# A product of a convolution moved from VectorE to GpSimd, a maximum read one tap later, and two rounding passes put side by side

## The chip, the cores and the metric

The kernel runs on the 8 cores of one Trainium2 chip. Every core runs the same program on its own half of one of four sequences, without talking to the others. The metric is the device time of the slowest core, in microseconds (us). A profiled execution also gives each core's span, from its first to its last instruction. Engine names as the profile writes them: PE is TensorE, DVE is VectorE, ACT is ScalarE, POOL is GpSimd, SP is SyncE.

## What is computed

The input x is 4 x 1024 x 256, float32. After a layer norm over the last axis (xn), two branches are added to x:

```
conv  = depthwise causal convolution of xn over tokens, 4 taps, + bias
xc    = silu(conv)
delta = softplus(xc Wd' + bd);  B = xc Wb';  C = xc Wc'          (16 states)
h_t   = exp(-exp(log_a) delta_t) h_(t-1) + delta_t xc_t B_t ;  y_t = sum_n h_t C_t
attn  = (y * sigmoid(xn Wg' + bg)) Wo' + bo
scale = max|kernel| / 7 ;  W = clip(round(kernel/scale), -8, 7) * scale
ffn   = xn W + bias + (xn a) b
out   = x + attn + ffn
```

## The kernel before, in words

A core takes 512 tokens ("MAIN") and, to know the state they start from, the 512 tokens ahead of them in reversed order ("PREFIX"; for the first half of a sequence these are multiplied away). The 256 features lie in two halves h of 128 partitions; a half of all tokens is one 128 x 512 tile, one PSUM bank. All engines run lists of instructions written out by hand; semaphores, each with a constant to wait for, are the only link between them. A helper called `link` increments a semaphore and (on GpSimd) waits for it at once; on VectorE the wait stands ahead of the instruction that needs it.

Front stage, about the first 30 us of a core:

- SyncE and ScalarE load x, the constants and the weights. VectorE takes the statistics, GpSimd the inverse roots (L309), and VectorE, ScalarE and GpSimd (L353) normalise the tokens by tiles. TensorE turns the normalised tiles into feature-major PSUM banks, and ScalarE copies the banks to `xn` in SBUF (`copy_turned`, L427; the semaphore `copied_act` counts 1 for PREFIX half 0, 2 for MAIN half 1, 3 for MAIN half 0).
- The convolution of PREFIX half 0 is done by TensorE (L772); PREFIX half 1 by VectorE into `acc` (L690 and three taps, L584). Each half of MAIN is done by VectorE in its PSUM bank: a first product in place (`main_first`, L596, which overwrites the bank and so waits for the copy out of it), then three taps (`main_tap`, L603), each of which reads the `xn` tile from SBUF and the sums from PSUM. The taps of the two halves alternate.
- VectorE then does `quantise` (L615, L618, L621): three operations that each read two SBUF tiles, in a chain. They need the scales from GpSimd (`scales_ready`, the end of `scales`, L318 to L329) and the near quotient `q_near`, made by ScalarE in two passes (L494: kernel times s_inv plus a large constant; L498: minus it). Behind `quantise` in VectorE's list stand the running sums of delta (`sum_steps`, L626), the copy of B and C (L711), `main_u` (L632, two SBUF inputs), `bp_tok` (L716), `first_times_b` (L642), and the first state (`start_state` L648, `clip` L669, `scan` L664).
- ScalarE's list after the copies: silu of PREFIX 1 and 0 (L437), first pass of `q_near`, silu of MAIN 1, second pass, silu of MAIN 0, softplus table, four softplus (L442), exp table, and the exponentials of the states (L449). TensorE's list: the projections of delta (L779) for PREFIX, then MAIN half 1, MAIN half 0, each waiting for its silu; then B and C (L794, L787), the spreading and turning of them (L800, L816), the gate (L834).
- GpSimd's list after the normalisation: `scales` (twelve operations on 128 x 1 columns), a_col (L357), bg (L359), half of WoT (L362, 128 x 512), bias sum (L364, two SBUF inputs, 128 x 256), xb (L366, two SBUF inputs, 128 x 1024), `u` of PREFIX (L370, two halves, two SBUF inputs each, which waits for ScalarE's softplus), two rounding passes on `q_val` (L377, after `quantise`), then for the 16 states exps times u (L335 by halves, L340 both halves) and u times B (L346, 128 x 256 each, part of the tiles; ScalarE does the others, L467).

The row of maxima: VectorE reduces |kernel| to a column (L692), TensorE turns and spreads it, VectorE reduces it again (L695, 128 x 128), and GpSimd's `scales` starts on that.

State stage, from about 40 us to 92 us: for each state n, ScalarE makes exps, GpSimd multiplies by u, VectorE forms the start state and scans, TensorE turns ub and the histories (L828, L863), adds the products with C (L873), and ScalarE multiplies by C (L457). The last part is the gate, the output projection (L882) and the store.

Of the kernel before, what the change touches and what calls it, by code (L numbers as in the profile page):

```python
# [7 lines left out]
ALU = mybir.AluOpType  # L8
# [6 lines left out]
P = 128  # L15
# [6 lines left out]
def build_program(L, D, STATE, TAPS, RANK):  # L22
# [34 lines left out]
    with ExitStack() as ctx:  # L57
        def sb(name, shape, dt=F32):
            return ctx.enter_context(nc.sbuf_tensor(name, shape, dt))

        def sem(name):
            return ctx.enter_context(nc.semaphore(name))
# [27 lines left out]
        xn = sb("xn", [P, 2, HALVES, T + PAD])  # L90

        acc = sb("acc", [P, T])
        xc = sb("xc", [P, 2, HALVES, T])
        delta_p = sb("delta_p", [P, HALVES, T])

# [78 lines left out]
        copied_act = sem("copied_act")  # L174
        pads_ready = sem("pads_ready")
        conv_link = sem("conv_link")
        conv_done = sem("conv_done")
        conv_done_dve = sem("conv_done_dve")
        xc_ready = sem("xc_ready")
# [109 lines left out]
        def _(pool):  # L289
            links = [0]  # L290

            def link(ins):
                links[0] += 1
                ins.then_inc(q_link, 1)
                pool.wait_ge(q_link, links[0])
# [19 lines left out]
            def scales():  # L315
                pool.wait_ge(max_all, 1)
                top = mx[:, 1:2]
                link(nc.gpsimd.tensor_scalar(s0, top, 1.0 / QMAX, None, ALU.mult))  # L318
                nc.gpsimd.tensor_tensor(s_inv, s0, minus_one[:], ALU.pow).then_inc(inverse_ready, 1)
                link(nc.gpsimd.tensor_copy(scale_hi[:, 0:1], s0))  # L320
                link(nc.gpsimd.tensor_scalar(s_lo, scale_hi[:, 0:1], -1.0, s0, ALU.mult, ALU.add))
                link(nc.gpsimd.tensor_scalar(s_res, scale_hi[:, 0:1], -QMAX, top, ALU.mult, ALU.add))
                link(nc.gpsimd.tensor_scalar(s_all, s_lo, -QMAX, s_res, ALU.mult, ALU.add))
                nc.gpsimd.tensor_scalar(s_q, s_all, 1.0 / QMAX, s0, ALU.mult, ALU.add).then_inc(scale_made, 1)
                pool.wait_ge(scale_made, 1)
                nc.gpsimd.tensor_scalar(s_neg, s_q, -1.0, 0.0, ALU.mult, ALU.add)
                link(nc.gpsimd.tensor_copy(scale_hi[:, 1:2], s_q))
                nc.gpsimd.tensor_scalar(ns_hi, scale_hi[:, 1:2], -1.0, 0.0, ALU.mult, ALU.add)
                nc.gpsimd.tensor_scalar(ns_lo, scale_hi[:, 1:2], 1.0, s_neg, ALU.mult, ALU.add  # L329
                                        ).then_inc(scales_ready, 1)  # L330
# [74 lines left out]
        def _(act):  # L405
# [23 lines left out]
            def silu(c, h):  # L429

                if (c, h) == (PREFIX, 0):
                    act.wait_ge(conv_done, 1)
                    conv = conv_ps
                else:
                    act.wait_ge(conv_done_dve, {(PREFIX, 1): 1, (MAIN, 1): 2, (MAIN, 0): 3}[c, h])
                    conv = acc[:] if c == PREFIX else xT_ps(MAIN, h)
                nc.scalar.activation(xc[:, c, h], conv, ACT.Silu, bias=col(CONV_B, h)).then_inc(xc_ready, 1)  # L437
# [45 lines left out]
            for pad in range(PAD):  # L483
# [9 lines left out]
            act.wait_ge(kern_loaded, 16)  # L493
            nc.scalar.activation(q_near[:], kern[:], ACT.Identity, bias=rounder[:, 0:1], scale=s_inv  # L494
                                 ).then_inc(q_near_ready, 1)
            silu(MAIN, 1)
            act.wait_ge(q_near_ready, 1)
            nc.scalar.activation(q_near[:], q_near[:], ACT.Identity, bias=rounder[:, 1:2]).then_inc(q_near_ready, 1)  # L498
            silu(MAIN, 0)
            nc.scalar.activation(tables[:, 2:3], steps[:, 0, PREFIX, 0:1], ACT.Softplus)  # L500
            for c in (PREFIX, MAIN):
# [42 lines left out]
        def _(dve):  # L544
# [44 lines left out]
                else:  # L589
                    ins.then_inc(conv_done_dve, 1)  # L590

            def main_first(h):

                sums = xT_ps(MAIN, h)
                dve.wait_ge(copied_act, 3 - h)
                link(nc.vector.tensor_scalar(sums, sums, col(TAP + PAD, h), None, ALU.mult))  # L596
                return steps_of_conv[0]

            def main_tap(h, k, last):

                dve.wait_ge(conv_link, last)
                sums = xT_ps(MAIN, h)
                ins = nc.vector.scalar_tensor_tensor(out=sums, in0=conv_tokens(MAIN, h, k), scalar=col(TAP + k, h),  # L603
                                                     in1=sums, op0=ALU.mult, op1=ALU.add)
                if k < PAD - 1:
                    link(ins)
                else:
                    ins.then_inc(conv_done_dve, 1)
                return steps_of_conv[0]
# [81 lines left out]
            dve.wait_ge(kern_loaded, 16)  # L691
            nc.vector.tensor_reduce(mx[:, 0:1], kern[:], AX.X, ALU.max, apply_absolute_value=True).then_inc(max_own, 1)  # L692
            prefix_tap(0)
            dve.wait_ge(max_rows, 1)
            nc.vector.tensor_reduce(mx[:, 1:2], max_ps, AX.X, ALU.max).then_inc(max_all, 1)  # L695
            prefix_tap(1)
            prefix_tap(2)
            at1 = main_first(1)
            dve.wait_ge(pads_ready, 1)
            at1 = main_tap(1, 0, at1)  # L700
            at0 = main_first(0)
            at1 = main_tap(1, 1, at1)
            at0 = main_tap(0, 0, at0)
            main_tap(1, 2, at1)
            at0 = main_tap(0, 1, at0)
            main_tap(0, 2, at0)
# [311 lines left out]
```

## Time and profile before

| what | value |
|---|---|
| time, median of 3 runs | 108.9 us (105.0 to 110.44) |
| time of the profiled execution | 104.75 us |
| spans of its cores 0 to 7 | 103.0, 102.4, 102.9, 101.9, 102.1, 102.2, 102.5, 102.1 us |
| mean granted TensorE clock, cores 0 to 7 | 0.966, 0.983, 0.983, 1.000, 0.997, 0.980, 1.000, 0.978 |
| busy on core 0: PE, DVE, ACT, POOL | 92.4, 87.4, 82.2, 80.6 us |

### The profile page before, as it was taken

To read this page: it belongs to the slowest core of one execution; us is meant where nothing else is said; L and a number is where in the kernel's file an instruction comes from. 1 tells how busy PE (TensorE), PEld (TensorE's weight loads), DVE (VectorE), ACT (ScalarE), POOL (GpSimd) and SP (SyncE) were. 2 spreads that over 40 slices of the span, in tenths; PEclk is the share of its full clock that TensorE was granted. 3 is DMA by queue.
4 is the path that set the end of the run, shared out by engine and by line. 5 is a ranking of instruction groups with operands and counts; after the bars stand their busy time and mean duration, and the time that the engine had idled before them with its cause. 6 is when DMAs were issued, how large, how long until landed. Compare 5 with 4: busy or idle time off the path is not lost.

```text
span 103.0 us, 2409 instructions; the slowest of 8 cores (101.9 to 103.0 us)
## 1 busy us (share of the span) xinstructions
PE 92.4 (90%) x588; PEld 71.4 (69%) x588; DVE 87.4 (85%) x162; ACT 82.2 (80%) x145; POOL 80.6 (78%) x111
## 2 busy tenths in 40 slices
PE   3999699989999999489889999999999998999690
PEld 1335453435998458369779999889999876889560
DVE  0257888999958968999999999999999989996771
ACT  0526868389997999999999999999999999967000
POOL 3033686882999999999999989999899999974600
PEclk9999999999855799999999999999999999999999
DMA  0989400000000000000000000000000000000005
GB/s 14 229 231 352 150 0 3 0 3 10 0 0 0 0 0 0 0 0 6 3 0 0 3 0 6 0 0 0 6 3 0 0 0 3 6 0 0 0 0 204
DMA packets 1948, 3.18 MB, mean 31 GB/s; under 512 B 256, under 2 KB 640, under 8 KB 1936
## 3 DMA queue, kind: packets, MB, share of 16 engines
q1 hardware_dynamic: 1488, 2.39, 7.7%
q10 hardware_dynamic: 448, 0.65, 2.1%
q8 instruction: 5, 0.08, 0.3%
q14 instruction: 7, 0.06, 0.2%
HBM read 2.51 MB, written 0.52 MB: 30 GB/s over the span
## 4 chain that ended last, share of the span: by engine, by line
PE 65%; DVE 11%; issue 9%; DMA 7%; ACT 2%; ACTq 2%; POOLq 1%; POOL 0%; DVEq 0%
PE banks L828 13%; PE banks L863 11%; PE banks L873 10%; PE banks L800 8%; DMA x_tok<-x 7%; PE banks L834 4%; PE banks L882 4%; PE banks L779 4%; PE banks L851 3%; DVE hist L664 2%; PE banks L787 2%; DVE acc L584 2%; PE banks L816 2%; PE banks L794 2%; ACTq L408 1%
## 5 line engine op out<-in xcount | busy, mean ns | idle before, releaser
L664 DVE TENSOR_TENSOR_SCAN hist<-exps,h,banks 128x512 f32<-128x512 f32 (+1 forms) x32 | 38.2, 1232 | 0.8 <-PE banks L828 0.5
L449 ACT ACTIVATE exps<-steps,a_col 128x1024 f32<-128x1024 f32 x32 | 35.7, 1197 | 0.0
L340 POOL TENSOR_TENSOR exps<-exps,u 128x1024 f32<-128x1024 f32 x13 | 30.8, 2371 | 1.3 <-ACT exps L449 1.2
L457 ACT ACTIVATE hc_tok<-banks,bc_tok 128x256 f32<-128x256 f32 x60 | 24.4, 530 | 1.4 <-PE banks L863 1.2
L648 DVE SCALAR_TENSOR_TENSOR exps<-exps,banks 128x512 f32<-128x512 f32 x32 | 20.5, 676 | 2.0 <-POOL exps L340 0.9
L346 POOL TENSOR_SCALAR ub_tok<-u_tok,bc_tok 128x256 f32<-128x256 f32 x47 | 21.8, 483 | 0.0
L828 PE MATMUL banks<-consts_sb,ub_tok 128*128 128x128 f32 x120 | 17.5, 276 | 2.9 <-issue 1.5
L828 PEld LDWEIGHTS banks<-consts_sb,ub_tok 128*128 128x128 f32 x120 | 13.0, 141 | 5.7 <-issue 5.5
L863 PE MATMUL banks<-consts_sb,hist 128*128 128x128 f32 x120 | 16.3, 274 | 0.3
L873 PE MATMUL banks<-consts_sb,hc_tok 128*128 128x128 f32 x120 | 15.2, 273 | 0.0
L863 PEld LDWEIGHTS banks<-consts_sb,hist 128*128 128x128 f32 x120 | 13.5, 141 | 1.7 <-issue 1.1
L873 PEld LDWEIGHTS banks<-consts_sb,hc_tok 128*128 128x128 f32 x120 | 13.5, 141 | 0.0
L800 PE MATMUL banks<-consts_sb,bp_tok 128*128 128x128 f32 x64 | 10.1, 283 | 0.9 <-DVE exps L648 0.9
L890 PE MATMUL banks<-warm 128*128 128x512 bf16 x28 | 9.1, 496 | 1.7 <-POOL warm L297 1.7
L800 PEld LDWEIGHTS banks<-consts_sb,bp_tok 128*128 128x128 f32 x64 | 7.8, 143 | 1.8 <-issue 1.8
L309 POOL TENSOR_TENSOR rstd<-var_eps,minus_half 128x2 f32<-128x2 f32 x4 | 2.8, 697 | 7.3 <-DVE neg_mean L572 7.3
L890 PEld LDWEIGHTS banks<-warm 128*128 128x128 bf16 x28 | 3.3, 121 | 6.6 <-issue 5.3
L779 PE MATMUL banks<-xc,WdT 128*128 128x512 f32 x16 | 7.3, 601 | 0.5 <-ACT xc L437 0.4
L335 POOL TENSOR_TENSOR exps<-exps,u 128x512 f32<-128x512 f32 x6 | 7.6, 1299 | 0.0
L467 ACT ACTIVATE ub_tok<-u_tok,bc_tok 128x256 f32<-128x256 f32 x13 | 7.1, 552 | 0.1
L563 DVE BATCH_NORM_STATS2 stats<-x_tok 128x6 f32<-128x256 f32 x8 | 3.0, 416 | 4.5 <-DMA x_tok<-x 4.5
L779 PEld LDWEIGHTS banks<-xc,WdT 128*128 128x128 f32 x16 | 2.9, 189 | 4.9 <-issue 4.8
(105 smaller groups left out, 122.0 us busy)
## 6 DMA issues: line engine op xcount, KB each, us to landing
x_tok<-x SPq DMA_DIRECT2D x2, 128.0 KB, 2.8
x_tok<-x ACTq DMA_DIRECT2D x2, 128.0 KB, 4.0
x_tok<-x SPq DMA_DIRECT2D x1, 256.0 KB, 5.8
kern_sb<-kern SPq DMA_DIRECT2D x1, 256.0 KB, 6.9
x_tok<-x ACTq DMA_DIRECT2D x1, 256.0 KB, 7.3
WdT<-wd_t SPq DMA_DIRECT2D x1, 256.0 KB, 7.3
WgT<-wg_t SPq DMA_DIRECT2D x1, 256.0 KB, 7.5
bias_sb<-bias SPq DMA_DIRECT2D x1, 256.0 KB, 7.7
```

What stands on the lines that cost most here:

```text
L340: nc.gpsimd.tensor_tensor(eu, eu, u[:, PREFIX], ALU.mult).then_inc(eu_ready, HALVES)
L346: ins = nc.gpsimd.tensor_scalar(ub_tok_slot(n)[:, tt], u_tok[:, tt], bc_tok[:, tt, n:n + 1], 0.0, ALU.mult, ALU.add)
L449: nc.scalar.activation(slot(n)[:, h], steps[:, h], ACT.Exp, scale=a_col[:, h, n:n + 1]).then_inc(exps_ready, 1)
L457: ins = nc.scalar.activation(hc_tok[:, n % HCS, tt], hT_ps[:, tt], ACT.Identity, scale=bc_tok[:, tt, STATE + n:STATE + n + 1])
L648: nc.vector.scalar_tensor_tensor(out=eu, in0=eu, scalar=1.0, in1=b_ps, op0=ALU.mult, op1=ALU.mult, accum_out=h0[:, n, h:h + 1]).then_inc(h ...
L664: nc.vector.tensor_tensor_scan(hist_slot(n)[:, h, tok], slot(n)[:, h, MAIN, tok], ub_ps(i)[:, tok], start, ALU.mult, ALU.add).then_inc(sca ...
L779: ins = nc.tensor.matmul(delta_ps(c, e), WdT[:, h, e * P:(e + 1) * P], xc[:, c, h], start=(h == 1), stop=(h == 0))
L800: ins = nc.tensor.transpose(to[:, tt * P:(tt + 1) * P], tok[:, tt, n:n + 1].broadcast_to([P, P]), ident[:])
L828: ins = nc.tensor.transpose(ub_ps(i)[:, tt * P:(tt + 1) * P], ub_tok_slot(n)[:, tt, h * P:(h + 1) * P], ident[:])
L863: ins = nc.tensor.transpose(hT_ps[:, tt, h * P:(h + 1) * P], hist_slot(n)[:, h, tt * P:(tt + 1) * P], ident[:])
L873: ins = nc.tensor.matmul(y_ps(j)[:, h, t * P:(t + 1) * P], hc_tok[:, n % HCS, 2 * j + t, h * P:(h + 1) * P], ident[:], is_transpose=True, ...
L890: nc.tensor.matmul(warm_ps, warm[:, 0:P], warm[:], start=True, stop=True)
```

## The change

GpSimd, in `scales`, after the reciprocal s_inv: a new wait for `copied_act` 3 and a new 128 x 512 product, MAIN half 0 of `xn` times the last tap's column, into a new SBUF tile `first_main`. VectorE no longer makes that product; its tap (0, 0) waits for the new product and reads it from SBUF where it read the PSUM sums before. VectorE reads the row of maxima after `prefix_tap(1)` where it stood ahead of it. ScalarE makes the second pass of `q_near` ahead of the silu of MAIN 1 where it stood behind it.

```
 # GpSimd, in scales()
                 nc.gpsimd.tensor_tensor(s_inv, s0, minus_one[:], ALU.pow).then_inc(inverse_ready, 1)
+
+                pool.wait_ge(copied_act, 3)
+                nc.gpsimd.tensor_scalar(first_main[:], own_tokens(MAIN, 0), col(TAP + PAD, 0), 0.0, ALU.mult, ALU.add
+                                        ).then_inc(first_made, 1)
                 link(nc.gpsimd.tensor_copy(scale_hi[:, 0:1], s0))
 # ScalarE
             nc.scalar.activation(q_near[:], kern[:], ACT.Identity, bias=rounder[:, 0:1], scale=s_inv
                                  ).then_inc(q_near_ready, 1)
-            silu(MAIN, 1)
             act.wait_ge(q_near_ready, 1)
             nc.scalar.activation(q_near[:], q_near[:], ACT.Identity, bias=rounder[:, 1:2]).then_inc(q_near_ready, 1)
+            silu(MAIN, 1)
             silu(MAIN, 0)
 # VectorE
-            def main_first(h):
-                sums = xT_ps(MAIN, h)
-                dve.wait_ge(copied_act, 3 - h)
-                link(nc.vector.tensor_scalar(sums, sums, col(TAP + PAD, h), None, ALU.mult))
+            def main_first():
+                sums = xT_ps(MAIN, 1)
+                dve.wait_ge(copied_act, 2)
+                link(nc.vector.tensor_scalar(sums, sums, col(TAP + PAD, 1), None, ALU.mult))
                 return steps_of_conv[0]
             def main_tap(h, k, last):
-                dve.wait_ge(conv_link, last)
                 sums = xT_ps(MAIN, h)
+                if (h, k) == (0, 0):
+                    dve.wait_ge(first_made, 1)
+                    dve.wait_ge(copied_act, 3)
+                else:
+                    dve.wait_ge(conv_link, last)
                 ins = nc.vector.scalar_tensor_tensor(out=sums, in0=conv_tokens(MAIN, h, k), scalar=col(TAP + k, h),
-                                                     in1=sums, op0=ALU.mult, op1=ALU.add)
+                                                     in1=first_main[:] if (h, k) == (0, 0) else sums,
+                                                     op0=ALU.mult, op1=ALU.add)
...
             prefix_tap(0)
+            prefix_tap(1)
             dve.wait_ge(max_rows, 1)
             nc.vector.tensor_reduce(mx[:, 1:2], max_ps, AX.X, ALU.max).then_inc(max_all, 1)
-            prefix_tap(1)
             prefix_tap(2)
-            at1 = main_first(1)
+            at1 = main_first()
             dve.wait_ge(pads_ready, 1)
             at1 = main_tap(1, 0, at1)
-            at0 = main_first(0)
             at1 = main_tap(1, 1, at1)
-            at0 = main_tap(0, 0, at0)
+            at0 = main_tap(0, 0, None)
             main_tap(1, 2, at1)
             at0 = main_tap(0, 1, at0)
             main_tap(0, 2, at0)
```

## Rows read from the trace of the kernel before

**Rows 1.** Spans and granted clock of two cores.
```profile
core 2: 102.9 us, clock 0.983
core 3: 101.9 us, clock 1.000
```
**Rows 2.** Waits on core 3, 25 to 92 us: total, times, longest.
```profile
DVE exps L648 <- POOL exps L340: 1.6, 4, 0.5
...
POOL exps L340 <- ACT exps L449: 0.2, 1, 0.2
```
**Rows 3.** Waits on core 0, 25 to 92 us.
```profile
POOL exps L340 <- ACT exps L449: 1.2, 5, 0.3
```
**Rows 4.** Timeline of GpSimd on core 3: start, duration.
```profile
25.18 2.50 POOL L370 TENSOR_TENSOR u<-delta_p,xc 128x512 f32<-128x512 f32 x2 [2.28 <-ACT delta_p L442]
...
86.92 2.50 POOL L335 TENSOR_TENSOR exps<-exps,u 128x512 f32<-128x512 f32 x2
```
**Rows 5.** Timeline of VectorE on core 0, the convolutions.
```profile
14.06 0.29 DVE L695 TENSOR_REDUCE mx<-banks 128x1 f32<-128x128 f32 x1
...
16.36 0.76 DVE L596 TENSOR_SCALAR banks<-banks,consts_sb 128x512 f32<-128x512 f32 x1
17.22 0.76 DVE L603 SCALAR_TENSOR_TENSOR banks<-xn,consts_sb,banks 128x512 f32<-128x512 f32 x1
17.89 0.75 DVE L596 TENSOR_SCALAR banks<-banks,consts_sb 128x512 f32<-128x512 f32 x1
18.55 3.58 DVE L603 SCALAR_TENSOR_TENSOR banks<-xn,consts_sb,banks 128x512 f32<-128x512 f32 x5
```
**Rows 6.** Timeline of ScalarE on core 0: copies, silu of MAIN 0, first exponentials.
```profile
15.67 1.07 ACT L427 COPY xn<-banks 128x512 f32<-128x512 f32 x2 [1.21 <-PE banks L760]
...
22.22 0.69 ACT L437 ACTIVATE xc<-banks,consts_sb 128x512 f32<-128x512 f32 x1 [0.22 <-DVE banks L603]
...
28.16 4.25 ACT L449 ACTIVATE exps<-steps,a_col 128x1024 f32<-128x1024 f32 x4
```
**Rows 7.** Timeline of TensorE on core 0: delta of MAIN.
```profile
21.54 3.67 PE L779 MATMUL banks<-xc,WdT 128*128 128x512 f32 x8 [0.36 <-ACT xc L437]
```
**Rows 8.** Timeline of GpSimd on core 0: normalisation, scales, what stands behind.
```profile
13.19 1.23 POOL L353 TENSOR_SCALAR xn_tok<-x_tok,mv,rstd 128x256 f32<-128x256 f32 x1
...
14.91 0.58 POOL L319 TENSOR_TENSOR sc<-sc,minus_one 128x1 f32<-128x1 f32 x1
15.45 0.19 POOL L320 CAST scale_hi<-sc 128x1 bf16<-128x1 f32 x1
...
18.21 0.27 POOL L329 TENSOR_SCALAR sc<-scale_hi,sc 128x1 f32<-128x1 bf16 x1
...
18.76 0.62 POOL L362 TENSOR_SCALAR WoT<-WoT 128x512 f32<-128x512 f32 x1
19.35 0.72 POOL L364 TENSOR_TENSOR bias_sb<-bias_sb 128x256 f32<-128x256 f32 x1
20.54 2.35 POOL L366 TENSOR_TENSOR xb<-x_tok,bias_sb 128x1024 f32<-128x1024 f32 x1 [0.47 <-POOL bias_sb L364]
...
34.82 2.31 POOL L346 TENSOR_SCALAR ub_tok<-u_tok,bc_tok 128x256 f32<-128x256 f32 x5
```
**Rows 9.** Timelines of VectorE and GpSimd on core 0, two-input operations that meet.
```profile
22.11 1.34 DVE L615 SCALAR_TENSOR_TENSOR q_res<-q_near,sc,kern_sb 128x512 f32<-128x512 f32 x1
23.55 0.75 DVE L618 SCALAR_TENSOR_TENSOR q_res<-q_near,sc,q_res 128x512 f32<-128x512 f32 x1
...
25.14 2.50 POOL L370 TENSOR_TENSOR u<-delta_p,xc 128x512 f32<-128x512 f32 x2 [2.25 <-ACT delta_p L442]
27.60 1.09 POOL L377 TENSOR_SCALAR q_val<-q_val 128x512 f32<-128x512 f32 x1
28.85 0.86 POOL L377 TENSOR_SCALAR q_val<-q_val 128x512 f32<-128x512 f32 x1 [0.15 <-POOL q_val L377]
```
**Rows 10.** Line L632 on core 0: shortest, median and longest duration in ns.
```profile
L632 DVE TENSOR_TENSOR u<-steps,xc x2: 684/892/1099, 27.5 to 28.1; 128x512 f32<-128x512 f32 x2
```

More of the change, by code:

```diff
@@ L92, in build_program @@
         acc = sb("acc", [P, T])
+        first_main = sb("first_main", [P, T])
         xc = sb("xc", [P, 2, HALVES, T])
@@ L176, in build_program @@
         conv_link = sem("conv_link")
+        first_made = sem("first_made")
         conv_done = sem("conv_done")
```

## The prediction, made before the changed kernel ran

> **What bounds the kernel now.** I read the spans of the cores first, then the waits and GpSimd's timeline of several cores, then the front stage engine by engine. The busy shares of the page say little: all four engines are at 78 to 90%. The waits say more. On core 3, whose TensorE clock was full throughout [rows 1], VectorE waits for GpSimd's products with u again and again (1.6 us in 4 waits), while GpSimd waits for ScalarE's exponentials only once, 0.2 us [rows 2]. From its first u at 25.18 to its last pair of products at 86.92, GpSimd on core 3 thus has 61.7 us of almost unbroken work [rows 4]: what starts that list late ends the core late. Core 0 differs. Its clock fell to the lower level for part of 27 to 35 us (mean 0.966), TensorE then held up ScalarE, and GpSimd lost 1.2 us in waits for exponentials [rows 3]; a delay of GpSimd could vanish in these. Core 2 (102.9) runs as core 3 does, shifted by 1.1 us from the start, since its first weights came late [rows 1]. So the end hangs on GpSimd's list in the cores at full clock, with ScalarE close behind it. The part to work out is from 14 to 37 us. All times below are core 0's until I come to the end.
>
> **VectorE's convolutions.** One product (L596 at 17.89) goes. Independent operations follow each other in 0.66 us (17.89 to 18.55), dependent ones in 0.86 (16.36 to 17.22) [rows 5]. With the product gone, tap (1,1) follows the tap it depends on, so that the step from (1,0) to (1,1) costs 0.86 where two steps took 1.33: all later taps are 0.47 earlier, not 0.66. The reduction L695 (0.29) behind the second prefix tap costs nothing: the MAIN product at 16.36 can't start before ScalarE's first copy, about 16.25 (half of the pair that runs from 15.67 to 16.74) [rows 5, 6], so at most 0.05 more is gained. The taps now end at 22.13 (18.55 + 3.58); they would end at 21.66, and tap (0,0) starts at about 18.7.
>
> **ScalarE and TensorE.** Silu of MAIN 0 moves from 22.22 to 21.75 and with it both tables, the softplus and the exponentials, from 28.16 to 27.7, if nothing else holds them [rows 6]. The second pass of q_near fills idle time ahead of the silu; as it ends before 20 us instead of 22.0, `quantise` no longer waits for it. TensorE only gains the 0.36 that it waits at 21.54 [rows 7], as it is busy with PREFIX before.
>
> **GpSimd.** The maximum comes at about 15.05 instead of 14.35, s_inv ends at 16.2 instead of 15.49; neither the wait for the copies nor ScalarE's first pass is later for it. The copy of MAIN 0 ends at 16.74 and a semaphore costs 0.1 (22.13 to 22.22) [rows 5, 6], so the new product starts at 16.85. The trace has no such 128 x 512 operation. Nearest in form is L346, the same two operations with a column: 0.46 for 256 elements (2.31 / 5), so up to 0.92; L362, with constants only, takes 0.62 for 512. The bounds are 0.6 and, from L353 (two columns, 1.23 for 256), 2.5 [rows 8]. I take 0.8: done at 17.65, a microsecond before VectorE's tap wants it. That wait should not show. What is queued behind it pays: L320 starts at 17.65 instead of 15.45, so everything down to xb is 2.2 us later. L329 ends at 20.7, L362 runs from 20.96 to 21.58, L364 from 21.55 to 22.27, and xb is ready to start at 22.74, to end at 25.09 [rows 8]. By itself this would cost nothing: u starts at 25.14 today after 2.25 idle us [rows 9], which cover the 2.2.
>
> **Where the cover is gone.** These idle 2.25 us are also where VectorE does `quantise`, three operations with two SBUF inputs. The first runs into today's xb (20.54 to 22.89): it lasts 1.34 instead of 0.75 and ends 0.56 after xb; the other two, with GpSimd idle, last 0.75 [rows 8, 9]. It goes the other way too: L377 lasts 1.09 and 0.86 beside `main_u` where L362, as large, lasts 0.62, and `main_u` lasts 0.68 once and 1.10 once [rows 8 to 10]. I read this as turns: whoever has started keeps the other out until its end. After the change all three operations of `quantise` fall among L362, L364, xb and u. Played by turns, with 0.56 of work for VectorE after its turn comes:
>
> - first: issued 21.65, L364 runs, starts at 22.27, ends 22.83; xb runs 22.83 to 25.1;
> - second: issued 22.9, ends 25.7; u of half 0 is put off to 25.7 to 26.9;
> - third: issued 25.8, ends 27.45; u of half 1 runs 27.45 to 28.65, where it ended at 27.64 (25.14 + 2.50): 1.0 later;
> - `sum_steps` behind it on VectorE starts at 27.45 instead of 25.11, 2.3 later, the copy of B and C ends near 29.9, and `main_u` is issued at 29.85 (27.5 today [rows 10]). It now meets the second L377 and the first products with u: GpSimd gains 0.7 of the stretched L377 pair but loses two turns of about 0.55. Its list is then about 1.3 late, `main_u` ends at 32.3 instead of 29.23, and the first exponentials wait for the sums, 28.7 instead of 28.16.
>
> If the new product lasts 0.9 or more, or L329 is 0.1 later, the first operation goes ahead of L364 instead. Then L364 starts at 22.34, the second operation ends at 23.5, xb runs 23.5 to 25.8, the third ends at 26.35, u ends at 28.8: GpSimd 1.15 late, VectorE 1.25. The two orders differ much for VectorE but little for GpSimd. Against either stands the one wait of 0.2 for exponentials [rows 2], which goes. So the cores at full clock end 1.0 to 1.3 later; I take 1.15.
>
> The Trainium skill (SBUF — State Buffer, "SBUF: two separate sides") says that VectorE and GpSimd share a port pair under an exclusive lock that is held for a whole instruction, with a VectorE operation of two SBUF inputs among those that take it. The rows of L615 alone would bear another reading, a slow share of the bandwidth; by the lock the sum is the one above, by sharing it is the third rival's.
>
> **The sum.** Core 2 gives 102.9 + 1.15 = 104.05 us [rows 1]; core 3's 101.9 gives 103.05. Core 0 has 1.2 us of waits to give [rows 3], but its TensorE would wait for B (the copy at 29.9 against 29.0) in the first order, so it ends between 102.8 and 104.2. Around the longest span lie 104.75 - 103.0 = 1.75 us. The time is 104.1 + 1.75 = 105.9 us against 104.75, 1.1% more. The runs shown have a median of 108.9, 4.15 above the profiled execution; a median drawn like that one would stand at 108.9 x 105.9 / 104.75 = 110.1. I give the time on the footing of the profiled execution, and let the range reach up to the other.
>
> **Rivals.**
> 1. *Not slower.* The collisions of `quantise` cost GpSimd nothing: only VectorE pays, or its operations fit between GpSimd's, so that u starts at 25.1, as it does now. For it: xb's own 2.35 shows no loss beside L615 [rows 8, 9], and 2.25 idle us are there. It decides if u (L370) starts before 25.3. Against it: the stretched L377. Then GpSimd-bound cores end where they do (0 to -0.2 for the exponentials' wait), and core 0, led by TensorE and ScalarE, up to 0.36 earlier: 104.4 to 104.75, say 104.6. The same result comes if the slowest core is one like core 0, which swallows the delay. Together 0.24.
> 2. *The product is dear.* With L353's price, 2.5 us, it ends at 19.35; VectorE waits 0.7 for it ahead of tap (0,0), and so does the tap (1,2) queued behind, which holds silu of MAIN 1. L362 starts at 22.65, `quantise` waits for the scales until 22.4, xb runs 25.35 to 27.65, and u starts 2.5 late; less the 0.2, 104.75 + 2.3 = 107.05. It decides from about 2 us. Against it: L346's form is the same as the new one. 0.07.
> 3. *Sharing, not turns.* GpSimd keeps its pace and VectorE runs at a quarter beside it: in L615, 0.78 us of overlap with xb did the work of about 0.19. The third operation of `quantise` then ends at 28, L377 waits for it, and `main_u` among GpSimd's unbroken products takes 2.7 us an operation instead of 0.6: over 3 us late, 107.8 or more. Against it: L377 was itself stretched, and of two equal `main_u` operations only one was. 0.06.
> 4. *Faster.* GpSimd is not the bound anywhere, and the 0.47 of ScalarE and VectorE arrives whole: 104.3. Even that isn't 2%. 0.05.
>
> **How the numbers follow.** Forecast 105.9 with chance 0.58, its own range 105.4 to 106.6. Rivals 1 and 4 have 0.29 and end at 104.3 to 104.75; rivals 2 and 3 have 0.13 and end at 107 and above. About 2% (2.1 us) is what a measurement of this kernel can tell from no change. Faster by over 2% needs 102.7, which no case gives: 0.02. Slower by over 2% needs 106.9: rivals 2 and 3 and the tail of the first order, 0.16. Within 2%: 0.82. The range takes in rival 4 below and the median's footing above: 104.4 to 110.0.
>
> **What would show it.** In the changed trace: the new product near 16.9 lasting 0.7 to 0.9, the tap (0,0) without a wait; taps ending 0.47 earlier; at least two of L615, L618, L621 far above 0.75, or GpSimd's L364, L366, L370 stretched or late; u (L370) starting at 25.7 to 26.4 and the last L335 about 1 us later in the cores at full clock. If L370 starts at 25.1 and the three last 0.75, the argument of turns is wrong; if GpSimd is late by 1 us and the spans are not, its list was not the bound.

## The result and the profile after

The changed kernel is slower: the ratio of its times to those of the kernel before is 1.020, 95% interval 1.011 to 1.029. The interval leaves out "no change", but does not settle whether the loss is above or below 2%. Its profiled execution took 107.88 us against 104.75. The medians are 110.92 us (five runs, 107.2 to 111.34) and 106.95 us (five runs, 105.0 to 110.44); both hold runs in which one die's TensorE clock was lower than the other's, and the ratio leaves these out. I had forecast 105.9 us and a range of 104.4 to 110.0. Part of the 3.1 us between the two profiled executions is not the change's. The slowest core is now core 2 (106.1 us, 102.9 before), whose first MAIN product starts at 18.28, where it started at 17.51 in the kernel before, as its loads came later: 0.8 of its 3.2 us.

Spans of three cores, and their mean granted clock; all eight are now between 0.951 and 0.968, where core 3 stood at 1.000 [rows 1]:

```profile
core 2: 106.1 us, clock 0.968
core 3: 104.7 us, clock 0.967
core 4: 104.6 us, clock 0.967
```

The timeline of VectorE on core 0, from the reduction to the end of `quantise` (start, duration), answers to [rows 5, 9]:

```profile
15.18 0.28 DVE L708 TENSOR_REDUCE mx<-banks 128x1 f32<-128x128 f32 x1
...
16.77 0.76 DVE L602 TENSOR_SCALAR banks<-banks,consts_sb 128x512 f32<-128x512 f32 x1 [0.24 <-ACT xn L433]
17.63 1.61 DVE L614 SCALAR_TENSOR_TENSOR banks<-xn,consts_sb,banks 128x512 f32<-128x512 f32 x2
19.16 0.75 DVE L614 SCALAR_TENSOR_TENSOR banks<-xn,consts_sb,first_main 128x512 f32<-128x512 f32 x1
19.82 2.26 DVE L614 SCALAR_TENSOR_TENSOR banks<-xn,consts_sb,banks 128x512 f32<-128x512 f32 x3
21.99 0.98 DVE L627 SCALAR_TENSOR_TENSOR q_res<-q_near,sc,kern_sb 128x512 f32<-128x512 f32 x1
23.08 1.03 DVE L630 SCALAR_TENSOR_TENSOR q_res<-q_near,sc,q_res 128x512 f32<-128x512 f32 x1
24.21 2.65 DVE L633 SCALAR_TENSOR_TENSOR q_val<-q_res,sc,q_near 128x512 f32<-128x512 f32 x1
```

The taps take less: from the start of the first MAIN product to that of `quantise` it is now 5.22 us (21.99 - 16.77), where it was 5.75 (22.11 - 16.36) [rows 5, 9]. Then the three operations that read two SBUF tiles take 0.98, 1.03 and 2.65 us, where they took 1.34, 0.75 and 0.75. GpSimd's timeline on the same core shows what they met:

```profile
17.33 0.69 POOL L324 TENSOR_SCALAR first_main<-xn,consts_sb 128x512 f32<-128x512 f32 x1 [0.73 <-ACT xn L433]
...
19.21 0.82 POOL L329 TENSOR_SCALAR sc<-sc 128x1 f32<-128x1 f32 x1 [0.17 <-POOL sc L328]
...
21.82 0.62 POOL L368 TENSOR_SCALAR WoT<-WoT 128x512 f32<-128x512 f32 x1
22.40 1.16 POOL L370 TENSOR_TENSOR bias_sb<-bias_sb 128x256 f32<-128x256 f32 x1
23.70 2.62 POOL L372 TENSOR_TENSOR xb<-x_tok,bias_sb 128x1024 f32<-128x1024 f32 x1
26.28 2.94 POOL L376 TENSOR_TENSOR u<-delta_p,xc 128x512 f32<-128x512 f32 x2
29.19 0.61 POOL L383 TENSOR_SCALAR q_val<-q_val 128x512 f32<-128x512 f32 x1
```

Read together, the two lists take turns. L627 is issued at 21.99 while L368 runs to 22.44, and ends at 22.97, half a microsecond after it. L370 (1.16, 0.72 before [rows 8]) ends at 23.56, about 0.6 after L627; L630 ends at 24.11, 0.55 after L370; xb ends at 26.32; L633 ends at 26.86, 0.54 after xb; u, two halves of 1.25, takes 2.94 since it stood behind L633.

The line with 0.82, L329 of the changed kernel, is one I had not looked for (it was L323 before; the L329 of the prediction is the last operation of `scales`, now L335). It works on a single column and took 0.27 like its neighbours before. It was issued at 19.21, while tap (0,0) ran (19.16 to 19.91). That tap now reads `xn` and `first_main`, two SBUF tiles, where it read one tile and a PSUM bank.

What follows on TensorE and ScalarE of core 0 (timelines):

```profile
29.43 0.83 PE L811 MATMUL banks<-consts_sb,bc_tok 128*128 128x128 f32 x4 [0.79 <-DVE bc_tok L722]
...
33.54 5.09 PE L845 MATMUL banks<-xn,WgT 128*128 128x512 f32 x8
```
```profile
22.18 0.69 ACT L443 ACTIVATE xc<-banks,consts_sb 128x512 f32<-128x512 f32 x1 [0.83 <-DVE banks L614]
...
28.14 4.34 ACT L455 ACTIVATE exps<-steps,a_col 128x1024 f32<-128x1024 f32 x4
33.84 1.07 ACT L518 COPY u_tok<-banks 128x512 f32<-128x512 f32 x2 [1.36 <-PE banks L827]
```

TensorE waits 0.79 us for VectorE's copy of B and C, ScalarE waits 1.36 for the turned u. The gate's eight matmuls take 5.09 us, where they took 4.57 on this core and 3.60 on the cores at full clock. On core 3, whose clock had not fallen before, windows of the two kernels show the clock (columns: window, its length, busy time and number of instructions of PE, of PE's weight loads, of DVE, ACT and POOL, then the granted clock, the DMA share and GB/s). The kernel before:

```profile
28.00:31.00 3.00, 2.93 (x24) 2.52 (x24) 2.75 (x5) 2.99 (x5) 2.85 (x4) 1.00 0.00 0
31.00:34.00 3.00, 3.00 (x8) 1.14 (x6) 2.91 (x5) 2.85 (x6) 3.00 (x3) 1.00 0.00 0
```

and the changed one:

```profile
28.00:31.00 3.00, 1.39 (x9) 0.83 (x8) 3.00 (x5) 3.00 (x4) 2.85 (x4) 0.90 0.00 0
31.00:34.00 3.00, 2.73 (x10) 2.24 (x11) 2.76 (x6) 1.64 (x3) 3.00 (x3) 0.50 0.00 0
34.00:37.00 3.00, 3.00 (x5) 1.21 (x4) 2.76 (x5) 2.85 (x5) 3.00 (x5) 0.50 0.00 0
```

TensorE was busy for 1.39 of 3 us where it had been busy for 2.93, and then ran at the lower level, 1.2 GHz, for over 6 us. The waits of core 3 from 25 to 92 us have turned as well: against [rows 2] it is now GpSimd that waits.

```profile
POOL exps L346 <- ACT exps L455: 2.0, 6, 0.5
...
DVE exps L660 <- POOL exps L346: 0.9, 3, 0.5
```

### The profile page after: what moved, and what is told of

It is laid out like the page before. It is cut to its first block, busy times and chain, and to the rows that moved or that the text cites. A ratio compares the mean times of both kernels' runs of the same rounds, so it can differ in the third digit from the quotient of the medians.

```text
span 106.1 us, 2410 instructions; the slowest of 8 cores (104.4 to 106.1 us)
## 1 busy us (share of the span) xinstructions
PE 92.8 (87%) x588; PEld 70.5 (66%) x588; DVE 89.7 (85%) x161; ACT 82.6 (78%) x145; POOL 82.7 (78%) x112
## 4 chain that ended last, share of the span: by engine, by line
PE 58%; issue 10%; DVE 10%; DMA 8%; ACT 7%; ACTq 1%; POOLq 1%; DVEq 0%; POOL 0%
PE banks L839 13%; PE banks L874 11%; PE banks L884 10%; DMA consts_sb<-consts 8%; PE banks L811 8%; PE banks L845 5%; PE banks L893 3%; PE banks L862 3%; DVE banks L614 2%; DVE hist L676 2%; PE banks L783 2%; PE banks L827 2%; ACTq L414 1%; ACT L506 1%; ACT L482 1%
## 5 line engine op out<-in xcount | busy, mean ns | idle before, releaser
L839 PE MATMUL banks<-consts_sb,ub_tok 128*128 128x128 f32 x120 | 17.5, 276 | 3.0 <-DVE hist L676 1.5
L884 PE MATMUL banks<-consts_sb,hc_tok 128*128 128x128 f32 x120 | 15.2, 273 | 0.0
L811 PE MATMUL banks<-consts_sb,bp_tok 128*128 128x128 f32 x64 | 10.1, 283 | 1.1 <-DVE exps L660 0.9
L341 POOL TENSOR_TENSOR exps<-exps,u 128x512 f32<-128x512 f32 x6 | 8.1, 1372 | 0.0
```

What stands on the lines that cost most here:

```text
L811: ins = nc.tensor.transpose(to[:, tt * P:(tt + 1) * P], tok[:, tt, n:n + 1].broadcast_to([P, P]), ident[:])
L839: ins = nc.tensor.transpose(ub_ps(i)[:, tt * P:(tt + 1) * P], ub_tok_slot(n)[:, tt, h * P:(h + 1) * P], ident[:])
L884: ins = nc.tensor.matmul(y_ps(j)[:, h, t * P:(t + 1) * P], hc_tok[:, n % HCS, 2 * j + t, h * P:(h + 1) * P], ident[:], is_transpose=True, ...
```

## The experiments

The cores start the front stage at times that differ by more than a microsecond from run to run with the arrival of the loads. So I compare cores by times counted from the start of the first MAIN product (L596, L602 after the change). In the table: end of `quantise`; start of the first exps times u on GpSimd; start of ScalarE's copy of u_tok; time of the gate's matmuls; mean granted clock; end of the span. Each is the row's time less that start (for core 0 before: 103.0 - 16.36 = 86.6).

| kernel, core | quantise ends | exps times u | u_tok | gate | clock | end |
|---|---|---|---|---|---|---|
| before, 3 | 8.8 | 13.3 | 16.0 | 3.60 | 1.000 | 85.5 |
| before, 0 | 8.8 | 13.3 | 16.6 | 4.57 | 0.966 | 86.6 |
| changed, 4 | 10.1 | 14.0 | 17.1 | 4.83 | 0.967 | 87.6 |
| changed, 3 | 10.1 | 14.0 | 17.1 | 5.71 | 0.967 | 88.5 |
| product alone, 1 | 10.1 | 14.0 | 16.7 | 3.60 | 0.983 | 86.6 |
| product alone, 2 | 10.1 | 14.0 | 17.1 | 4.66 | 0.964 | 87.8 |
| product on ScalarE, 2 | 9.1 | 13.0 | 15.8 | 3.60 | 0.983 | 85.6 |
| product on ScalarE, 5 | 10.3 | 12.9 | 17.5 | 5.29 | 0.968 | 88.4 |
| changed, xb last, 1 | 7.9 | 13.2 | 15.5 | 3.60 | 1.000 | 84.8 |
| changed, xb last, 5 | 7.9 | 13.2 | 16.1 | 4.59 | 0.966 | 86.3 |
| VectorE late, 3 | 8.8, then 1.3 more | 13.1 | 17.4 | 5.20 | 0.968 | 88.0 |
| GpSimd late, 6 | 8.8 | 14.7 | 16.0 | 3.60 | 0.982 | 86.5 |
| changed, kept warm, 4 | 10.1 | 14.0 | 16.1 | 3.60 | 1.000 | 86.3 |

### Which part of the change

The product alone: the changed kernel with the two small edits undone.

```
             prefix_tap(0)
-            prefix_tap(1)
             dve.wait_ge(max_rows, 1)
             nc.vector.tensor_reduce(mx[:, 1:2], max_ps, AX.X, ALU.max).then_inc(max_all, 1)
+            prefix_tap(1)
...
+            silu(MAIN, 1)
             act.wait_ge(q_near_ready, 1)
             nc.scalar.activation(q_near[:], q_near[:], ACT.Identity, bias=rounder[:, 1:2]).then_inc(q_near_ready, 1)
-            silu(MAIN, 1)
             silu(MAIN, 0)
```

> The product moved to GpSimd, the maximum and the near quotient where they were. Theory (turns: two-input operations of VectorE and GpSimd keep each other out, and the product pushes GpSimd's list among them): nearly the whole loss is here, since the product starts with the copy of MAIN 0 either way. u (first L370) starts about 9.5 us after the first MAIN product where it starts 8.8 after it in the kernel before, the third operation of quantise lasts over 2 us, TensorE waits 0.5 us or more for the copy of B and C, and the time is 1.5 to 2.5% above the kernel before. Rival (the loss comes from the maximum taken later or the order of the passes): within 0.7% of the kernel before.

Measured: 1.020 (1.011 to 1.030). On core 2 the three operations take 0.93, 1.03 and 2.66 us. The product alone brings a loss as large as that of the whole change.

The two small edits without the product, in the kernel before:

```
             prefix_tap(0)
+            prefix_tap(1)
             dve.wait_ge(max_rows, 1)
             nc.vector.tensor_reduce(mx[:, 1:2], max_ps, AX.X, ALU.max).then_inc(max_all, 1)
-            prefix_tap(1)
...
-            silu(MAIN, 1)
             act.wait_ge(q_near_ready, 1)
             nc.scalar.activation(q_near[:], q_near[:], ACT.Identity, bias=rounder[:, 1:2]).then_inc(q_near_ready, 1)
+            silu(MAIN, 1)
             silu(MAIN, 0)
```

> The two small edits without the product. Theory of turns: the maximum one tap later makes GpSimd's list 0.7 us later, so xb still runs when quantise starts (its first operation stretched to about 2.3 us) and its third meets u; u starts 0.3 to 0.7 us later than in the kernel before, the time is 0 to 0.8% above it. Rival (small edits cost as much as the product): 1.5% or more above. If the turns did nothing, 0.3% below.

Measured: 1.002 (0.998 to 1.005). The first operation of `quantise` does meet xb, which runs to 23.76 on core 3, and VectorE's timeline there shows the turn: it ends at 24.31 (22.33 + 1.98), again 0.55 after xb.

```profile
22.33 1.98 DVE L615 SCALAR_TENSOR_TENSOR q_res<-q_near,sc,kern_sb 128x512 f32<-128x512 f32 x1
24.42 0.75 DVE L618 SCALAR_TENSOR_TENSOR q_res<-q_near,sc,q_res 128x512 f32<-128x512 f32 x1
25.27 0.75 DVE L621 SCALAR_TENSOR_TENSOR q_val<-q_res,sc,q_near 128x512 f32<-128x512 f32 x1
```

The third operation meets u as well, but goes first by 0.17 us, so that here GpSimd pays:

```profile
25.44 2.94 POOL L370 TENSOR_TENSOR u<-delta_p,xc 128x512 f32<-128x512 f32 x2 [1.68 <-ACT delta_p L442]
```

On core 3 `quantise` ends 0.6 us later than before (9.37 us after the first MAIN product against 8.77) and GpSimd's first product with u starts 0.5 later (13.85 against 13.31). A delay of this size on both lists is borne.

### Is it GpSimd's lateness?

The product on ScalarE, in the PSUM bank. GpSimd's xb then starts 2.1 us (core 5) or 2.5 (core 2) earlier than on core 0 of the changed kernel, counted from the first MAIN product:

```
-                pool.wait_ge(copied_act, 3)
-                nc.gpsimd.tensor_scalar(first_main[:], own_tokens(MAIN, 0), col(TAP + PAD, 0), 0.0, ALU.mult, ALU.add
-                                        ).then_inc(first_made, 1)
...
             silu(PREFIX, 0)
+            act.wait_ge(copied_act, 3)
+            nc.scalar.activation(xT_ps(MAIN, 0), xT_ps(MAIN, 0), ACT.Identity, scale=col(TAP + PAD, 0)
+                                 ).then_inc(first_made, 1)
...
-                                                     in1=first_main[:] if (h, k) == (0, 0) else sums,
+                                                     in1=sums,
```

> The changed kernel with the product made by ScalarE in its PSUM bank after the silu of PREFIX 0, nothing of it on GpSimd. VectorE has one product less, as in the changed kernel, and tap (0,0) has one SBUF input again. Theory of turns: GpSimd's list is 1.5 us earlier than in the changed kernel, its small operation L329 lasts 0.27 again and not 0.82, u starts 0 to 0.8 us later than before; time 0 to 1% above the kernel before and about 1% below the changed one. Rival (what costs is the new wait and order on VectorE, not GpSimd's list): as slow as the changed kernel, 2% above.

Measured: 1.022 (1.013 to 1.031). Two local forecasts held (the tap reads one SBUF tile, and the column operation lasts 0.26). The others did not: u starts 0.3 us earlier than in the kernel before, not later, and the time is that of the changed kernel. VectorE's timeline on core 5:

```profile
22.87 2.33 DVE L626 SCALAR_TENSOR_TENSOR q_res<-q_near,sc,kern_sb 128x512 f32<-128x512 f32 x1
25.31 0.75 DVE L629 SCALAR_TENSOR_TENSOR q_res<-q_near,sc,q_res 128x512 f32<-128x512 f32 x1
26.16 1.63 DVE L632 SCALAR_TENSOR_TENSOR q_val<-q_res,sc,q_near 128x512 f32<-128x512 f32 x1
```

and on core 2:

```profile
21.91 1.98 DVE L626 SCALAR_TENSOR_TENSOR q_res<-q_near,sc,kern_sb 128x512 f32<-128x512 f32 x1
24.00 0.75 DVE L629 SCALAR_TENSOR_TENSOR q_res<-q_near,sc,q_res 128x512 f32<-128x512 f32 x1
24.85 0.75 DVE L632 SCALAR_TENSOR_TENSOR q_val<-q_res,sc,q_near 128x512 f32<-128x512 f32 x1
```

Same kernel, same run. GpSimd's u on core 5 and on core 2:

```profile
25.97 2.95 POOL L372 TENSOR_TENSOR u<-delta_p,xc 128x512 f32<-128x512 f32 x2 [1.32 <-ACT delta_p L444]
```
```profile
25.02 2.93 POOL L372 TENSOR_TENSOR u<-delta_p,xc 128x512 f32<-128x512 f32 x2 [1.68 <-ACT delta_p L444]
```

It starts 0.19 ahead of L632 on core 5 and 0.17 behind it on core 2. Of the 1.2 us by which `quantise` ends later on core 5, 0.9 are this turn and 0.35 the longer one with xb. Core 5 ends 88.4 us after its first product, core 2 85.6. Not all of the 2.8 is the order's: core 4, with the order of core 2 (`quantise` ends at 9.1) but a clock of 0.967, ends at 87.1. In core 5 GpSimd's list is 0.4 us *earlier* than in the kernel before (12.9 against 13.3 in the table), and the core still ends 2.9 later than core 3 before. So GpSimd's lateness is not needed for the loss; VectorE's and what follows from it is enough. Two further kernels each made one engine late and not the other. VectorE, in the kernel before:

```
             quantise()
+            dve.wait_ge(delta_ready, 1)
+            for i in range(2):
+                nc.vector.tensor_scalar(scratch[:, i], delta_ps(PREFIX, 0), 1.0, None, ALU.mult)
             sum_steps(0)
```

> The kernel before with two extra 128 x 512 copies on VectorE (PSUM to a scratch tile, 0.66 us each) between quantise and sum_steps; nothing else is touched, and the output is the same. It makes VectorE 1.3 us late as in the changed kernel, GpSimd not. Theory (what costs is VectorE's lateness: the copy of B and C and main_u come late, TensorE and then ScalarE wait, TensorE's clock falls): TensorE waits for the copy of B and C, ScalarE's copy of u_tok starts about 17.1 us after the first MAIN product instead of 16.0, granted clock near 0.967 on most cores, time 1.5 to 2.5% above the kernel before. Rival (GpSimd's lateness costs): within 0.5%.

Measured: 1.019 (1.009 to 1.028). ScalarE waits as it does after the change (core 3's timeline):

```profile
34.56 1.07 ACT L513 COPY u_tok<-banks 128x512 f32<-128x512 f32 x2 [1.33 <-PE banks L820]
```

GpSimd, in the kernel before:

```
+            pool.wait_ge(delta_ready, 1)
+            for i in range(2):
+                nc.gpsimd.tensor_scalar(scratch[:, i], xc[:, PREFIX, 1], 1.0, 0.0, ALU.mult, ALU.add)
             for h in range(HALVES):
                 pool.wait_ge(delta_ready, h + 1)
```

> The kernel before with two extra 128 x 512 products on GpSimd (0.6 us each, into a scratch tile) ahead of u; VectorE's list is untouched, the output is the same. It makes GpSimd 1.2 us late from u on. By my prediction (the cores at full clock end with GpSimd's list): u ends 1.2 us later and the spans grow by 1.0, time 0.8 to 1.2% above the kernel before, clocks as before. Theory that only VectorE's lateness costs: within 0.5%.

Measured: 1.010 (1.004 to 1.015). GpSimd's timeline on core 6 shows the load and, in 3.01 instead of 2.50, one more meeting:

```profile
25.91 1.20 POOL L371 TENSOR_SCALAR scratch<-xc 128x512 f32<-128x512 f32 x2 [2.28 <-ACT delta_p L446]
27.07 3.01 POOL L374 TENSOR_TENSOR u<-delta_p,xc 128x512 f32<-128x512 f32 x2
```

Both lists are tight: 1.2 to 1.4 us on GpSimd cost 1.0%, 1.3 us on VectorE cost 1.9%. Some of the 1.0% may be the clock's too, as no core of this kernel kept it full (0.981 to 0.984). After the change VectorE is 1.3 late and GpSimd 0.7, and the loss is about that of the VectorE delay alone. Whether GpSimd's delay adds a little to it is more than intervals of 0.9% to either side can tell.

### TensorE's clock

Why does VectorE's delay of 1.3 us cost 2 us and more? In the table the clock is the difference. The changed kernel with three, two and three matmuls of zeros in TensorE's new waits, into banks that are overwritten afterwards:

```
             project_prefix_b()
+            keep_warm_in(banks[:, 5], 3)
             pe.wait_ge(bc_ready, 1)
             spread(b_first_ps, bc_tok, 0).then_inc(b_first_done, 1)
+            keep_warm_in(banks[:, 5], 2)
             pe.wait_ge(u_ready[MAIN], 1)
             turn_u(0)
-            pe.wait_ge(bp_ready, 1)
             pe.wait_ge(delta_ready, 3)
+            keep_warm_in(b_ps, 3)
+            pe.wait_ge(bp_ready, 1)
             fill_b(0)
```

> The changed kernel with eight matmuls of zeros (128 x 512, bf16, 0.21 us each at the full clock) in TensorE's three waits ahead of the spread of B, the turning of u and fill_b(0); they are overwritten. If the clock falls because TensorE waits there, granted clock rises from 0.967 towards 0.98 to 1.0 on most cores, the gate stage takes 3.6 us instead of 4.1 to 5.7, and the time is 0.5 to 1.2% below the changed kernel (1.0 to 1.5% above the kernel before). Rival (the fall has another cause, as it comes in the kernel before too, where TensorE does not wait): clocks near 0.967 as in the changed kernel and time 2% above the kernel before.

Measured: 1.013 (1.003 to 1.023) against the kernel before. The clock stands at 0.997 to 1.000 on four cores, 0.983 or 0.984 on three, 0.968 on one, and the gate takes 3.60 us on all eight. Windows of core 4, here

```profile
28.00:30.00 2.00, 1.80 (x12) 1.03 (x12) 2.00 (x3) 2.00 (x2) 1.85 (x3) 1.00 0.00 0
30.00:32.00 2.00, 1.99 (x14) 1.24 (x13) 1.90 (x4) 2.00 (x3) 2.00 (x2) 1.00 0.00 0
```

and in the changed kernel:

```profile
28.00:30.00 2.00, 1.19 (x11) 1.12 (x11) 2.00 (x4) 1.99 (x4) 2.00 (x3) 0.87 0.00 0
30.00:32.00 2.00, 1.88 (x8) 1.13 (x6) 1.90 (x4) 2.00 (x3) 1.84 (x3) 0.50 0.00 0
```

With VectorE and GpSimd as late as after the change, core 4 ends at 86.3 with the full clock and at 87.6 without, against 85.5 for a core of the kernel before at full clock: on this core 0.8 us of the loss are the late lists, 1.3 the clock. Over all eight cores the ends average 85.7 us in the kernel before, 87.8 after the change and 86.6 here, so that a good half of the 2.1 us comes back. The intervals of the two ratios (1.013 and 1.020) overlap; the split rests on the cores of one profiled execution of each kernel.

### Taking the meetings away

The bias sum and xb moved from the front to the end of GpSimd's list, where it waited 2 us; once in the changed kernel, once in the kernel before:

```
-            pool.wait_ge(bias_loaded, 16)
-            nc.gpsimd.tensor_tensor(bias[:, 0], bias[:, 0], bias[:, 1], ALU.add).then_inc(bias_summed, 1)
-            pool.wait_ge(bias_summed, 1)
-            nc.gpsimd.tensor_tensor(xb[:], x_tok[:, MAIN], bias[:, 0].unsqueeze(1).broadcast_to([P, TT, D]),
-                                    ALU.add).then_inc(x_added, 1)
...
                 times_u(LAST, h)
-            pool.wait_ge(x_added, 1)
-            pool.wait_ge(linear_copied, 1)
-            nc.gpsimd.tensor_tensor(xb[:, 2:TT], xb[:, 2:TT], linear_sb[:], ALU.add).then_inc(xb_ready, 1)
+            pool.wait_ge(bias_loaded, 16)
+            nc.gpsimd.tensor_tensor(bias[:, 0], bias[:, 0], bias[:, 1], ALU.add).then_inc(bias_summed, 1)
+            pool.wait_ge(bias_summed, 1)
+            nc.gpsimd.tensor_tensor(xb[:], x_tok[:, MAIN], bias[:, 0].unsqueeze(1).broadcast_to([P, TT, D]),
+                                    ALU.add).then_inc(x_added, 1)
...
                                         ).then_inc(hc_last_ready, 1)
+            pool.wait_ge(x_added, 1)
+            pool.wait_ge(linear_copied, 1)
+            nc.gpsimd.tensor_tensor(xb[:, 2:TT], xb[:, 2:TT], linear_sb[:], ALU.add).then_inc(xb_ready, 1)
```

> The changed kernel with the bias sum and xb (two-input operations of GpSimd) moved from the front to the end of GpSimd's list, ahead of and behind the last products, where GpSimd waits 2 us for c_last; the addition of the linear part stands behind hc_last. The product stays on GpSimd. Theory of turns: the three operations of quantise last 0.75 to 0.8 each and end 7.7 to 7.9 us after the first MAIN product (10.1 in the changed kernel, 8.8 before), u starts 8.3 to 8.7 after it, TensorE does not wait for the copy of B and C; time 0.5 to 1.5% below the kernel before. Rival (the clock of TensorE or the late scales cost, not the meetings with xb): still 1% or more above the kernel before.

Measured: 0.997 (0.993 to 1.001). On core 3 `quantise` now reads:

```profile
22.59 0.98 DVE L627 SCALAR_TENSOR_TENSOR q_res<-q_near,sc,kern_sb 128x512 f32<-128x512 f32 x1
23.68 0.75 DVE L630 SCALAR_TENSOR_TENSOR q_res<-q_near,sc,q_res 128x512 f32<-128x512 f32 x1
24.53 0.75 DVE L633 SCALAR_TENSOR_TENSOR q_val<-q_res,sc,q_near 128x512 f32<-128x512 f32 x1
```

One instruction group moved takes the whole 2% back, with the product still on GpSimd. The gain that I expected beyond that is smaller than forecast: VectorE's list is 0.9 us earlier than in the kernel before (7.9 against 8.8), but the first exps times u is only 0.15 earlier.

> The kernel before with only the bias sum and xb moved to the end of GpSimd's list; the product stays on VectorE. The first operation of quantise meets nothing and lasts 0.75 instead of 1.34, VectorE's list is 0.6 us earlier. Theory: time 0 to 0.8% below the kernel before, and since the product costs nothing once xb is away, no slower and no faster than the changed kernel with xb away (0.3% below) by more than 0.3%. Rival (the product on GpSimd has a cost of its own besides the meetings): 0.5% or more below the changed kernel with xb away.

Measured: 0.996 (0.992 to 1.000). The changed kernel and the kernel before, each with xb last, take the same time within their intervals of 0.4% to either side: nothing is left to see of a price of the product once xb is away.

The product on ScalarE with xb last, both edits as shown above:

> The product on ScalarE in its PSUM bank and the bias sum and xb last. Nothing two-input of GpSimd meets quantise. Theory: quantise ends 7.9 to 8.2 us after the first MAIN product (10.3 on most cores with xb in front), u_tok at 15.5 to 15.7, and the 2.2% loss of the product on ScalarE with xb in front is gone: time 0 to 0.6% below the kernel before. Rival (the product on ScalarE costs by itself): 1% or more above.

Measured: 0.997 (0.993 to 1.001); `quantise` ends at 7.85 on all cores, its operations take 0.74, 0.75 and 0.75. The 2.2% of the same product with xb in front are gone, so they too were the meetings.

### Trying to win more from the clock

Fewer matmuls of zeros in the three places, and all eight, in the changed kernel with xb last; and the fewer in the kernel before. The fewer against the eight:

```
-            keep_warm_in(banks[:, 5], 3)
             pe.wait_ge(bc_ready, 1)
             spread(b_first_ps, bc_tok, 0).then_inc(b_first_done, 1)
-            keep_warm_in(banks[:, 5], 2)
+            keep_warm_in(banks[:, 5], 1)
...
-            keep_warm_in(b_ps, 3)
+            keep_warm_in(b_ps, 2)
```

> The changed kernel with the bias sum and xb last and with three matmuls of zeros: one ahead of the wait for main_u of half 0, two ahead of the wait for bp_tok. Theory (the product on GpSimd is harmless once VectorE's quantise meets nothing, and TensorE's clock takes back part of the gain): more cores at a granted clock of 0.98 to 1.0 than without the three, spans from the first MAIN product near 84.9 where it stays at 1.0; time 0.4 to 0.9% below the kernel before. Rival (the clock falls here for another reason than the waits): clocks as without the three (five of eight under 0.983) and time 0 to 0.4% below.

> The same with all eight matmuls of zeros (three, two, three). Without VectorE's lateness TensorE has no 0.8 us wait there that they could fill, so they delay the spread of B by 0.6 us and the gate; but the gate has slack at the full clock. Theory: clock 1.0 on nearly all cores, time 0.3 to 0.8% below the kernel before. If the delay of TensorE counts: 0 to 0.5% above.

> The kernel before with the three matmuls of zeros of the first of these four. In it TensorE has no wait there to fill on most cores (half of them fall to the lower clock all the same). Theory (waits make the fall likelier, but are not its only cause): clocks and time within 0.4% of the kernel before. If the three keep the clock up here too: granted clock 0.99 to 1.0 on most cores and time 0.4 to 0.8% below.

Measured: 0.998 (0.991 to 1.004), 1.005 (0.998 to 1.011) and 1.010 (1.006 to 1.015). With the few, the clock was 0.998 to 1.000 on four of eight cores (one without them), and such cores end at 84.9 to 85.3, but one core stood at 0.964 and ended at 86.9: the slowest core sets the time. With all eight, the cores at full clock start the gate 15.2 us after the first product and one whose clock fell (0.967) at 18.5. In the kernel before they cost 1%, which I had not expected; its profiled execution shows four cores at 0.999 to 1.000 and one at 0.965 that ends 87.3 us after its first product. The gains of 0.4 to 0.9% and 0.3 to 0.8% that I had expected of the first two did not come. No version is clearly below the kernel before.

## Why the prediction was wrong

**The meetings: right.** Turns, not sharing; `quantise` among GpSimd's operations; the order was the second of the two that I gave, the first operation ahead of L364 (L370 after the change). The prediction had, for that order, u ending 1.15 later and VectorE 1.25; counted from the first MAIN product u ends 1.17 later (12.45 against 11.28) and `quantise` 1.30. Behind u GpSimd then won half a microsecond back that I had not counted, as the first rounding pass met nothing (0.61, where it took 1.09 [rows 9]): its first product with u is 0.7 late. The Trainium skill (SBUF — State Buffer, "SBUF: two separate sides") puts such turns down to an exclusive lock, held for the whole instruction, between a VectorE operation with two SBUF inputs and a GpSimd operation that reads SBUF; the pairs of rows above agree, with 0.53 to 0.57 us from the end of the GpSimd operation to the end of the VectorE operation that waited for it.

**The product: right, with a hole.** 0.69 us (taken as 0.8), 0.56 after the first MAIN product (0.49), no wait on VectorE, taps 0.53 earlier (0.47). What I missed is that tap (0,0) itself became an operation with two SBUF inputs: it held the changed kernel's L329 for 0.55 us. My condition "or L329 is 0.1 later" was met by it: the last operation of `scales` ended 4.8 us after the first MAIN product (21.53 - 16.77), where I had 4.3 (20.7 - 16.36). It chose the order: without it L370 would have started at 21.85 (22.40 - 0.55), ahead of `quantise` at 21.99. The condition was mine, the cause I had not seen.

**"What starts that list late ends the core late": a part, not the whole.** GpSimd is tight in the kernel before (the GpSimd delay cost 1.0%, near what I forecast for such a shift), but with the product on ScalarE GpSimd was early and the loss the same. I had carried VectorE's 1.25 us only as far as GpSimd's slack and noted TensorE's wait for the first order alone. In the second order VectorE's copy of B and C also came after TensorE was free (wait 0.79), and ScalarE waited 1.36 for the turned u. Core 0, of which I thought that it could swallow the delay, did not: it ends 87.8 us after its first MAIN product, where it ended after 86.6.

**The term left out: TensorE's clock.** This is the step that failed: I took each core's clock as it was, which puts its price at nothing, and gave no reason. On core 3 the waits left TensorE busy for 1.39 of 3 us, and it then ran at the lower level; all eight cores did so for a part of their span (0.951 to 0.968), where three had been at or near full clock. That fall, with the waits it lengthens, is the 1.3 us between core 4 after the change and the same core kept warm. My term of 1.15 us for the cores at full clock stands at 0.8 where the clock was kept; with the clock it is 2.1 and more.

So the forecast of 1.1% had the sign and the first mechanism, and half of the size. Of the rivals, the dear product (0.69), the sharing and the two that were not slower fell; none of them had the clock. The profiled execution's 107.88 lies 2.0 above the forecast on its footing; the median of 110.92 lies above the range of 104.4 to 110.0, whose upper end was the median's footing for a 1.1% loss.

**What stays open.** Why the clock falls on some cores of the kernel before, in which TensorE hardly waits (on core 0 it was busy for all of 26 to 28 us, in which the fall began), and why three matmuls of zeros cost it 1%. So the waits are not the only thing that brings the clock down, and one core fell in spite of the eight matmuls of zeros. How much the 0.55 us of the changed kernel's L329 cost by themselves was not tried apart from the rest.

## What to carry to other kernels

Moving an operation to GpSimd is priced not by its duration but by what it pushes: line up every GpSimd operation behind it with every VectorE operation that reads two SBUF tiles, and play them by turns. Look also at the consumer: an input that moves from PSUM to SBUF made a harmless VectorE operation here one that takes turns. And where a delay leaves TensorE waiting for a microsecond in a full stage, add the price of its clock, which here (1.3 us on one core) was more than that of the late lists (0.8).

## What the runs showed of the hardware

- A GpSimd operation on a 128 x 1 column took 0.82 us instead of 0.27 when issued 0.05 us after a VectorE operation of 0.75 us with two SBUF inputs.
- Where two operations were issued within 0.2 us of each other, the order decided 0.9 us of VectorE's time; two cores of one run that differed by it (and by 0.35 us of another meeting) ended 2.8 us apart. A third, in the order of the earlier one but with a clock of 0.967, ended 1.3 us before the later one (0.968).
- Matmuls of zeros in TensorE's waits brought the granted clock from 0.951 to 0.968 up to 0.983 or more on seven of eight cores. On the one where it fell in spite of them they stood in the way: the gate started 18.5 us after the first MAIN product instead of 15.8; with xb last, 18.5 instead of 15.2.
